# v projected with nine products of 128 output rows a group in place of sixteen of 64, and copied by ScalarE by halves of the partitions without a mask

**Trace summary.** How to read it: one execution, slowest core, us unless ns; L and a number is a source line. 1 busy time by engine, 2 the same in 40 slices (tenths; PEclk the granted TensorE clock), 3 DMA queues, 4 the chain that set the end, 5 groups by cost and what they waited for, 6 DMA issues and landing times.

```text
span 714.2 us, 20338 instructions
## 1 busy us (share of the span) xinstructions
PE 593.6 (83%) x5361; PEld 366.6 (51%) x5361; DVE 490.8 (69%) x1654; ACT 411.2 (58%) x934; POOL 445.9 (62%) x416
## 2 busy tenths in 40 slices
PE   1898898888888888730599999999899899999991
PEld 0465566665655565520355555555555555555550
DVE  3578778888887888741267767677677676667672
ACT  1678667887776777520255555555556455555551
POOL 1111757777766676577376766766666666676666
PEclk9999979999999999755599999999999999999996
DMA  9500000100000011012244444343443434434442
GB/s 330 238 10 10 24 24 26 34 24 26 24 24 25 24 34 28 23 30 72 32 48 47 39 48 45 41 49 37 48 45 39 48 37 48 45 40 49 39 47 15
DMA packets 84050, 34.20 MB, mean 48 GB/s; under 512 B 80430, under 2 KB 80942, under 8 KB 83502
## 3 DMA queue, kind: packets, MB, share of 16 engines
q0 software_dynamic: 27504, 10.10, 15.3%
q1 hardware_dynamic: 56510, 23.68, 13.2%
HBM read 20.21 MB, written 13.34 MB: 47 GB/s over the span
## 4 chain that ended last, share of the span: by engine, by line
PE 39%; issue 11%; DMA 8%; POOL 8%; ACT 3%; DVE 2%; POOLq 1%; DVEq 1%; SPq 0%; ACTq 0%
PE bank L547 15%; DMA out<-y_out,token 8%; PE bank L561 8%; POOL out L1123 4%; POOL expert_rows L1073 3%; PE bank L401 2%; PE bank L413 2%; PE bank L529 2%; PE bank L391 2%; PE bank L552 1%; PE bank L491 1%; ACT xn L611 1%; PE bank L385 1%; PE bank L484 1%; PE bank L548 1%
## 5 line engine op out<-in xcount | busy, mean ns | idle before, releaser
L1123 POOL DMA_INDIRECT out<-y_out,token x159 | 246.8, 1552 | 122.6 <-DVE y_out L1024 65.1
L547 PE MATMUL bank<-xs,w_sb 64*128 64x384 f32 x510 | 183.2, 501 | 15.5 <-DVE y_out L1024 12.9
L548 PE MATMUL bank<-xs,w_sb 64*128 64x384 f32 x510 | 183.8, 502 | 0.0
L1073 POOL DMA_INDIRECT expert_rows<-rows,slot_u x144 | 142.0, 986 | 53.5 <-issue 38.3
L704 ACT ACTIVATE gate_h<-bank 128x384 f32<-128x384 f32 x255 | 125.0, 491 | 71.8 <-PE bank L548 71.2
L1042 DVE TENSOR_TENSOR hid<-gate_h,bank 128x384 f32<-128x384 f32 x255 | 139.8, 553 | 38.5 <-ACT gate_h L704 23.3
L547 PEld LDWEIGHTS bank<-xs,w_sb 64*128 64x128 f32 x510 | 91.4, 189 | 100.1 <-issue 58.4
L561 PE MATMUL bank<-hid,w_sb 128*64 128x384 f32 x612 | 110.0, 495 | 0.2 <-DVE hid L1042 0.2
L548 PEld LDWEIGHTS bank<-xs,w_sb 64*128 64x128 f32 x510 | 91.4, 189 | 0.0
L1022 DVE COPY token<-meta 128x2 uint16 x156 | 30.8, 198 | 66.3 <-DMA out<-y_out,token 65.8
L713 ACT ACTIVATE y_odd<-bank 64x384 f32<-64x384 f32 x51 | 24.8, 487 | 85.2 <-PE bank L561 85.2
(11 more groups left out here) (124 smaller groups left out, 965.4 us busy)
## 6 DMA issues: line engine op xcount, KB each, us to landing
xin<-expert_rows SPq DMA_DIRECT2D x51, 99.0 KB
xin<-expert_rows SPq DMA_DIRECT2D x51, 96.0 KB
w_sb<-w SPq DMA_DIRECT2D x1, 3072.0 KB, 22.7
out<-y_out,token POOLq DMA_INDIRECT x159, 3.2
out<-res_all SPq DMA_DIRECT2D x18, 128.0 KB
expert_rows<-rows,slot_u POOLq DMA_INDIRECT x144
x_all<-x_win SPq DMA_DIRECT2D x1, 1664.0 KB, 9.2
res_all<-x_res SPq DMA_DIRECT2D x1, 1664.0 KB, 12.8
```

The costliest lines, as they stand in the source:

```text
L547: pe.matmul(ps_h[c % RING], w13_sb[0:C, e, c, :], xs[0:C, :], start=True, stop=True)
L548: pe.matmul(ps_g[c % RING], w13_sb[C:2 * C, e, c, :], xs[C:2 * C, :], start=True, stop=True).then_inc(s_h, 1)
L1073: pool.indirect_dma_start(rows_dram, bass.IndirectOffsetOnAxis(ap=slot_u[:, spar, i // 2, i % 2:i % 2 + 1], axis=0), rows[:, spar, i // 2, ...
L1123: pool.indirect_dma_start(out, bass.IndirectOffsetOnAxis(ap=token[:, c:c + 1], axis=0), y_out[:, c, :], None, compute_op=ALU.add).then_inc ...
```

**Old kernel.**

- time, median of 3: 719.44 us (716.73 to 721.93)
- time of the profiled execution: 716.07 us
- its span: 714.2 us
- PE busy, of the span: 593.6 us (83%)
- DVE busy: 490.8 us (69%)
- POOL busy: 445.9 us (62%)
- ACT busy: 411.2 us (58%)
- granted TensorE clock, whole span: 0.944
- granted clock, 40 to 88, 88 to 200, 200 to 320 us: 0.99, 0.96, 0.90
- v products (L515): from 19.5 to 283.6 us, x576 records

**Task.**

```python
x = x + _L0_conv_ref(_ln_c(x), L0_conv_W_qkv, L0_conv_b_qkv, L0_conv_W_proj, L0_conv_b_proj)
t = _to_tokens(x)
t = t + _L0_ffn_ref(_ln_t(t), L0_ffn_router_w, L0_ffn_w1, L0_ffn_w2, L0_ffn_w3)
...
# _L0_conv_ref: B_ windows of N = 64 tokens, HEADS = 8, HD = 8
qkv = x.reshape(Bs * H * W, C) @ W_qkv + b_qkv
qkv = qkv.reshape(B_, N, 3, HEADS, HD).transpose(2, 0, 3, 1, 4)
q, k, v = (qkv[0], qkv[1], qkv[2])
...
attn = jnp.einsum('bhnd,bhmd->bhnm', q * SCALE, k)
attn = attn.reshape(Bs, nWm, HEADS, N, N) + mask[None, :, None, :, :]
attn = jax.nn.softmax(attn, axis=-1).reshape(B_, HEADS, N, N)
out = jnp.einsum('bhnm,bhmd->bhnd', attn, v)
```

**Modification.** On TensorE, an inner product now takes two neighbouring windows of xt as weights (128 tokens, 64 channels), so that one product puts window w - 1 on output partitions 0 to 63 and window w on 64 to 127. Seven such products and two edge products of 64 x 64 make nine. All read partitions 0 to 63 of xt and of the weights. The columns of partitions 0 to 63 are thereby shifted by one window. ScalarE copies only the halves that hold values: on partitions 0 to 63 in two pieces because of the shift, on 64 to 127 in one. The zeros of v_bd are written once by VectorE before the first group.

```diff
@@ on TensorE @@
-                    for w in range(2 * G):
-                        for half in range(2):
-                            own = slice(half * C, (half + 1) * C)
-                            mm = pe.matmul(ps_v[own, w * C:(w + 1) * C], xt[own, w * N:(w + 1) * N], wqkv_sb[own, W_V:W_V + C], start=True, stop=True)
+
+                    pe.matmul(ps_v[0:C, 0:C], xt[0:C, (2 * G - 1) * N:2 * G * N], wqkv_sb[0:C, W_V:W_V + C], start=True, stop=True)
+                    pe.matmul(ps_v[C:2 * C, 0:C], xt[0:C, 0:N], wqkv_sb[0:C, W_V:W_V + C], start=True, stop=True)
+                    for w in range(1, 2 * G):
+                        mm = pe.matmul(ps_v[:, w * C:(w + 1) * C], xt[0:C, (w - 1) * N:(w + 1) * N], wqkv_sb[0:C, W_V:W_V + C], start=True, stop=True)
                     mm.then_inc(s_v, G)
@@ on ScalarE @@
-                    for h in range(2):
-                        mm = act.activation(v_bd[:, :, :, :, h * HD:(h + 1) * HD].rearrange("p g w a d -> p (g w a) d"),
-                                            v[:, :, h * HD:(h + 1) * HD], ACT.Copy, scale=v_mask[:, h:h + 1])
-                    mm.then_inc(s_vbd, G)
+                    own = v_bd[:].rearrange("p g w a d -> p (g w a) d")
+                    act.activation(own[0:C, 0:8 * G - 4, 0:HD], v[0:C, 4:8 * G, 0:HD], ACT.Copy)
+                    act.activation(own[0:C, 8 * G - 4:8 * G, 0:HD], v[0:C, 0:4, 0:HD], ACT.Copy)
+                    act.activation(own[C:2 * C, :, HD:2 * HD], v[C:2 * C, :, HD:2 * HD], ACT.Copy).then_inc(s_vbd, G)
@@ on VectorE, ahead of the first group @@
+            dve.memset(v_bd[0:C, :, :, :, HD:2 * HD], 0.0)
+            dve.memset(v_bd[C:2 * C, :, :, :, 0:HD], 0.0)
```

**After the run.** Slower: a run takes 0.73% more time than it did.

The changed kernel takes 724.57 us (median of 26 runs, 714.05 to 747.55), the kernel before 716.60 us (median of 26, 709.43 to 723.01). The ratio of the two is 1.0073, with a 95% interval of 1.0041 to 1.0105, and so by the ratio the change costs some 5 us; the medians are 8.0 us apart, the means of all 26 runs 9.8 us (725.96 and 716.19). The ratio leaves out runs that lie over 1.5% above the fastest of their kernel, the medians do not, and the execution that was profiled (729.76 us, span 727.9 us) is above the median.

What follows compares the result with a forecast made beforehand. In the attention half TensorE and ScalarE hand groups back and forth, TensorE waiting for ScalarE's k_bd. Leftover product work of 0 to 5 us, partly absorbed, was counted as 2: 719.4 + 2 = 721.4 us, range 716 to 727.

Steps and rivals of the forecast that it cites:

- The products do not overlap: TensorE's v products, attention half: the nine, all reading partitions 0 to 63, run without overlap, 18 records in 1.85 to 2.14 us.
- The wait takes it up: Before the scores, TensorE's 0.80 us wait for k_bd takes most of 0.8 to 1.1 us more a group, leaving 0 to 0.3.
- Some of it absorbed by other engines: Of the 0 to 5 us delay to the scores over 18 groups, some is absorbed where GpSimd sets the pace.
- The copies and the memsets: ScalarE's three copies cost about the 0.85 us of two masked ones, gaining nothing; two memsets cost under 1 us once.
- The way to the other side: Busier TensorE, granted only 0.90 clock over 120 us, gets more and wins back about 4 us: some 716 us; no separate chance.

**Why the prediction was right in direction and range, and its sum too small.**

**What the change cost.** The forecast was 2 us slower, most likely within 1%; measured were 0.73% by the ratio (0.41 to 1.05), some 5 us, and 9.8 us in the mean of all 26 runs. The main cause is that the nine v products, seven of them with 128 output rows, take TensorE 0.8 us a group longer than the sixteen with 64, and more where it is at half clock. This costs in two ways. Where the wait behind the products is too short to hide it, above all in the opening groups, it costs whatever the clock does later: with nine products in the first four groups alone the kernel took 721.12 us, ratio 1.0074, as much as the whole change; with nine in the other fourteen alone the ratio was 1.0005 (0.9957 to 1.0052). And in a quarter of the runs the clock stays at half for longer: the mean of all runs with nine in the other fourteen was 7.5 us over the kernel before.

**The products do not overlap: right for the wide ones.** I expected that products which all read partitions 0 to 63 would run one after another, at 0.103 to 0.119 us a record. Measured were 0.121 us a record (fourteen wide ones from 120.01 to 121.71 us), where 32 narrow ones had taken 1.15 us in all. From the first v product to the scores it was 1.94 us with 0.80 us of wait in it, and is 1.96 us without a wait: 0.82 us more work, the low end of the 0.8 to 1.1 forecast. The Trainium skill, "TensorEngine Tiling (Array Packing)", section Tiling Modes, says that different tiles of the array can load weights and multiply in parallel; the trace agrees, since the old products used both partition halves and came at one record in 0.036 us, where the wide ones use one half. The shared input partitions are not the whole reason, though: the four records of the two edge products also read partitions 0 to 63, write different output halves, start in pairs 0.01 us apart and take 0.27 us together up to the first wide one. The Trainium skill, "TensorE: Matmul & The Clock Gate", section LDWEIGHTS, says that a weight load costs by its columns and not by the partitions it contracts over; the rows are in keeping with that: a wide record, with 128 weight columns on 64 partitions, takes 0.121 us and so is not shorter than one of the router, with 128 columns on 128 partitions, at 0.103 us. The two differ in more than that, though (64 and 16 columns are multiplied), and no run separates it.

**The wait takes it up: right in the middle of the loop, wrong at both ends.** The step that missed is that at most 0.3 us a group is left over, the same in all 18 groups. The forecast took one steady group, whose wait for k_bd (the block of keys that ScalarE prepares for the scores) was 0.80 us, as the pattern of all. In twelve groups it holds: eight of them together are 0.48 us longer. The first four are shaped otherwise. In the first one TensorE is at half clock, 1.2 GHz, so that fourteen wide records take 3.24 us and the scores come 1.25 us later; in the next three the wait was 0.3 to 0.4 us, not 0.80. From group to group these four are longer by 1.16, 0.39, 0.41 and 0.16 us, 2.1 us together. The row for it was in the timeline of before: 1.97 us for the first group's products, where the others took 1.15. In the last two groups, too, only 0.32 us lay behind the products, and each is 0.5 us longer.

**Some of it absorbed by other engines: not seen.** The sum took 2 us of the 0 to 5 us that its rows gave, since GpSimd would set the pace in places. With the nine products doubled in fourteen groups, two groups at full clock took 1.88 us each more than before; the first nine account for 0.06 of that, and the second nine are 1.96 us of work.

**A second fall of the clock: not foreseen.** In the profile of the changed kernel the clock is at half for 3.4 us between 36 and 42 us, which makes the second group 1.5 us longer. With the sixteen products put back in the first group alone that fall was gone and the third group's products came 2.7 us earlier (47.50 instead of 50.16 us); at equal time at half clock (each run's span brought to 80 us at half clock, by the slope of 0.387 us a microsecond that 28 runs of the changed kernel give) the kernel lost 3.4 us over the one before instead of 5.4. That one group is worth 1.9 us of the 5.4 us is shown (error 0.4); that all of its fall of the clock follows from it is not, as a kernel with sixteen products there fell as well.

**The copies and the memsets: right.** Three copies take 0.82 us where two masked ones took 0.85, and ScalarE then waits for TensorE. With copies and memsets alone the kernel took 717.43 us, ratio 1.0001 (0.9956 to 1.0046). The memsets delay the first product by some 0.4 us.

**The way to the other side fell.** I held it possible that a busier TensorE would be granted more clock. The opposite was seen. With the nine products doubled in fourteen groups, mean time at half clock rose from 84 to 155 us and the kernel took 774.34 us, 31 us more than the 743 us to which the added work came. With nine once in the loop, 18 of 66 runs of four kernels had over 115 us at half clock; with sixteen there, none of 76. For the change itself the means are 94 us against 83 us for the kernel before, worth 0.387 x 11 = 4 us in the mean of all runs, beside the 5.4 us at equal time at half clock. What makes the clock fall is not settled by these runs.

**Open.** Put together from the traces (0.4 us for the memsets, 2.1 for the opening, 0.06 x 12 = 0.7 for the middle of the loop, 1.0 for the last two groups) the cost at equal time at half clock is 4.2 us. The runs show 5.4 us, and 3.8 us for the first four groups, where the rows give 2.5. So 1.2 to 1.3 us are not placed, in the first four groups as it seems. The second fall of the clock costs 1.5 us there where the average of 0.387 counts 1.3, which leaves about 1 us. One candidate, not tested, is the opening at half clock, which the measure does not see: in two of five profiles with sixteen products in the first group the first scores ran at full clock already (1.09 us, not 1.99), and with the copies and memsets alone the first group was 1.1 us shorter so (12.89 instead of 13.98 us); none of the three profiles with nine has it.

**What to carry to other kernels.**

Fewer and larger products are not less work where the small ones ran side by side: count the time per record and the partitions that each reads. A wait that swallows more work in a steady group is to be looked up in the first and the last groups too, where the pipeline is not full and TensorE may be at half clock. Look at the mean and the spread of all runs as well as at the ratio: here the ratio put the loss at 5 us and the mean at 9.8. When a kernel's runs spread by more than the effect, set each run's span against its granted clock before comparing.

**What the runs showed of the hardware that was not expected.**

- TensorE's clock goes from 2.4 to 1.2 GHz in stretches in which it works without a wait. With the v products doubled, fourteen records from 213.61 us took 2.74 us instead of 1.77, and TensorE had not waited since 206.77 us. The Trainium skill, "TensorE: Matmul & The Clock Gate", Part 1, has activity release the clock and idleness lower it; here the measurement differs, for more work went with more time at half clock (155 us against 84 us with the products doubled; 94 against 84 us over 66 and 76 runs with nine products in the loop and with sixteen).
- A microsecond at half clock goes with 0.39 us more span on average in this kernel (correlation 0.994 over 28 runs), and runs of one program on one core had between 61 and 146 such microseconds, over which the time spreads from 714 to 747 us.
- The granted clock reads 1.00 until its first change, also while the products of the opening take twice their time (1.99 us for the scores at 22.10 us, 1.09 us later): the length of a record tells what the clock column does not. Those scores took 1.99 us in the kernel before and 1.09 us, at the same place, in two other kernels with the same products there.
